# Last attention: one head's product at a time, and the weighing of the values in two halves

## The edit

`score`, `maximum` and `weigh` get an argument more. A round is now four parts. Each part makes a quarter of the round's products for maxima (one head each), then one head's exponent product, u = 1 ahead of u = 0; parts 2 and 3 then weigh one half of the 512 queries for both exponent tiles of the round before. The mask products of a diagonal tile follow each head's product for maxima at once, and for the exponents the second head's.

```diff
-            def score(e):
+            def score(e, u):
                 B, p, s, j, q0 = work[e]
-                if j == 0:
-                    pe.wait_ge(placed[B % 2], 64 * (B // 2 + 1))
-                if e >= E_RING:
-                    pe.wait_ge(weighted, e - E_RING + 1)
-                for u in range(2):
-                    rows = slice(u * HB, (u + 1) * HB)
-                    mm = pe.matmul(exp_ps[:, e % E_RING, u, q0:CH], kk[p % 2][u][rows, j * P:(j + 1) * P],
-                                   q[p % 2][rows, s * CH + q0:(s + 1) * CH], start=True, stop=True)
+                if u == 1:
+                    if j == 0:
+                        pe.wait_ge(placed[B % 2], 64 * (B // 2 + 1))
+                    if e >= E_RING:
+                        pe.wait_ge(weighted, e - E_RING + 1)
+                rows = slice(u * HB, (u + 1) * HB)
+                mm = pe.matmul(exp_ps[:, e % E_RING, u, q0:CH], kk[p % 2][u][rows, j * P:(j + 1) * P],
+                               q[p % 2][rows, s * CH + q0:(s + 1) * CH], start=True, stop=True)
+                if u == 1:
+                    return
...
-            def maximum(n):
+            def maximum(n, u):
...
+                g, r = slot(n, u), u * HB
+                if g >= M_RING:
+                    pe.wait_ge(reduced, g - M_RING + 1)
...
-            def weigh(e):
+            def weigh(e, half):
                 B, p, s, j, q0 = work[e]
...
+                first, last = max(q0, half * CH // 2), (half + 1) * CH // 2
+                if first >= last:
+                    return
                 for u in range(2):
                     at, r = ((2 * p + u) * QT + j) * (D3 + 1), j % 2 * HB + 32 * u
-                    mm = pe.matmul(out_ps[r:r + 32, q0:CH], v_all[:, at:at + 32], weights[:, e % PW_RING, u, q0:CH],
-                                   start=(j < 2), stop=(j >= SB * s + SB - 2), skip_group_check=True)
-                mm.then_inc(used, 1)
+                    mm = pe.matmul(out_ps[r:r + 32, first:last], v_all[:, at:at + 32], weights[:, e % PW_RING, u, first:last],
+                                   start=(j < 2 and half == 0), stop=(j >= SB * s + SB - 2), skip_group_check=True)
+                if half == 1:
+                    mm.then_inc(used, 1)
...
-                if i < BATCHES:
-                    half = (before[i] + before[i + 1] + 1) // 2
-                    maxima(before[i], half)
-                    score(2 * i)
-                    score(2 * i + 1)
-                    maxima(half, before[i + 1])
-
-                    if before[i] == TOTAL3 and before[i - 1] < TOTAL3:
-                        turn(NB3 - 1)
-                if i >= 1:
-                    weigh(2 * i - 2)
-                    weigh(2 * i - 1)
+                slots = round_slots(before[i], before[i + 1]) if i < BATCHES else []
+                for part in range(4):
+                    maxima(slots, part, 4)
+                    if i < BATCHES:
+                        score(2 * i + part // 2, 1 - part % 2)
+                    if i >= 1 and part >= 2:
+                        weigh(2 * i - 2, part - 2)
+                        weigh(2 * i - 1, part - 2)
+                if i < BATCHES and before[i] == TOTAL3 and before[i - 1] < TOTAL3:
+                    turn(NB3 - 1)
```

More of the change, by code:

```diff
@@ L719, in maximum @@
                 width = (t + 1) * P if ck == s else CH
[L720 to L727, removed]
+                g, r = slot(n, u), u * HB
+                if g >= M_RING:
+                    pe.wait_ge(reduced, g - M_RING + 1)
+                mm = pe.matmul(max_ps[:, g % M_RING, 0:width], q[p % 2][r:r + QROWS, (SB * s + t) * P:(SB * s + t + 1) * P],
+                               kk[p % 2][u][r:r + QROWS, ck * CH:ck * CH + width], start=True, stop=True)
                 if ck == s:
-                    for u in range(2):
-                        pe.matmul(max_ps[:, slot(n, u) % M_RING, t * P:width], k["ident16"][:, :], k["causal16"][:, :],
-                                  start=False, stop=True, skip_group_check=True).then_inc(max_ready, 1)
+                    mm = pe.matmul(max_ps[:, g % M_RING, t * P:width], k["ident16"][:, :], k["causal16"][:, :],
+                                   start=False, stop=True, skip_group_check=True)
+                mm.then_inc(max_ready, 1)
             def turn(B):
@@ L738, in turn, with round_slots, maxima @@
                              k["ident"][:, :]).then_inc(max_ready, 1)
-            def weigh(e):
+            def weigh(e, half):
                 B, p, s, j, q0 = work[e]
-                if j == 0 and B:
-                    pe.wait_ge(emitted, B)
-                pe.wait_ge(weighted, e + 1)
+                if half == 0:
+                    if j == 0 and B:
+                        pe.wait_ge(emitted, B)
+                    pe.wait_ge(weighted, e + 1)
+                first, last = max(q0, half * CH // 2), (half + 1) * CH // 2
+                if first >= last:
+                    return
                 for u in range(2):
                     at, r = ((2 * p + u) * QT + j) * (D3 + 1), j % 2 * HB + 32 * u
-                    mm = pe.matmul(out_ps[r:r + 32, q0:CH], v_all[:, at:at + 32], weights[:, e % PW_RING, u, q0:CH],
-                                   start=(j < 2), stop=(j >= SB * s + SB - 2), skip_group_check=True)
-                mm.then_inc(used, 1)
[L751 to L754, removed]
+                    mm = pe.matmul(out_ps[r:r + 32, first:last], v_all[:, at:at + 32], weights[:, e % PW_RING, u, first:last],
+                                   start=(j < 2 and half == 0), stop=(j >= SB * s + SB - 2), skip_group_check=True)
+                if half == 1:
+                    mm.then_inc(used, 1)
+            def round_slots(first, last):
+                return [(n, u) for n in range(first, last) for u in range(3) if u < 2 or n in turn_after and n < TOTAL3 - 1]
+            def maxima(slots, part, parts):
+                for n, u in slots[len(slots) * part // parts:len(slots) * (part + 1) // parts]:
+                    if u < 2:
+                        maximum(n, u)
+                    else:
                         turn(turn_after[n])
@@ L781, in _ @@
                 ends.setdefault(min(after, BATCHES), []).append(n)
-            maxima(0, before[0])
+            maxima(round_slots(0, before[0]), 0, 1)
             for i in range(BATCHES + 1):
-                if i < BATCHES:
-                    half = (before[i] + before[i + 1] + 1) // 2
-                    maxima(before[i], half)
-                    score(2 * i)
-                    score(2 * i + 1)
-                    maxima(half, before[i + 1])
-                    if before[i] == TOTAL3 and before[i - 1] < TOTAL3:
-                        turn(NB3 - 1)
-                if i >= 1:
-                    weigh(2 * i - 2)
-                    weigh(2 * i - 1)
+                slots = round_slots(before[i], before[i + 1]) if i < BATCHES else []
[8 more added lines that the diff above has]
+                    turn(NB3 - 1)
                 for n in ends.get(i, []):
```

## What the kernel has to compute

```python
def attention(x, w_attn, w_proj):            # per head, T tokens, 16 channels
    q, k, v = split(x @ w_attn)
    att = (q @ k.T) / sqrt(16)
    att = where(causal, att, -inf)
    att = softmax(att)
    return (att @ v) @ w_proj
```

## Where the time went without the edit

| what | before |
|---|---|
| time, median of three runs | 2787.83 us |
| profiled execution, its time | 2793.85 us |
| profiled execution, span of its slowest core | 2792.1 us |
| the last attention's reductions, first to last start | 1586.0 to 2461.8 us |
| TensorE busy in 2100 to 2200 us | 95.80 us |
| ScalarE busy in 2100 to 2200 us | 66.22 us |
| reductions for maxima, count and mean | 1152, 640 ns |
| exponentials, count and mean | 576, 952 ns |

### One profiled run, no edit

One profiled execution on the slowest core, in us unless ns is written; L12 is line 12 of the kernel. 1 busy time (PEld: TensorE's weight loads), 2 busy tenths in 40 slices (PEclk: granted clock), 3 DMA queues, 4 the chain that ended last, 5 costly groups with the idle time before them and its releaser, 6 DMA issues. The chain is left out here.

```text
span 2792.1 us, 38931 instructions; the slowest of 8 cores (2773.4 to 2792.1 us)
## 1 busy us (share of the span) xinstructions
PE 2356.4 (84%) x13161; PEld 1248.3 (45%) x13161; DVE 2015.0 (72%) x3797; ACT 1494.1 (54%) x2755; POOL 809.7 (29%) x602
## 2 busy tenths in 40 slices
PE   4989956888887688777978789999999999977898
PEld 3767732333333235555756333333333333323565
DVE  5767765999999976555556578778888887646443
ACT  4867844555555444444720335556666666634564
POOL 2233223878888840000054420000000000012442
PEclk9999977888888999999989779799999999988999
DMA  3000001322222300000000330001001000025552
GB/s 107 2 2 2 2 24 35 99 80 80 80 80 80 93 14 1 1 1 1 1 9 1 69 124 29 3 5 51 9 7 54 5 5 5 26 70 167 168 151 63
DMA packets 61464, 126.16 MB, mean 45 GB/s; under 512 B 11004, under 2 KB 39012, under 8 KB 55588
## 3 DMA queue, kind: packets, MB, share of 16 engines
q1 hardware_dynamic: 60548, 112.99, 13.7%
q0 software_dynamic: 720, 10.68, 1.0%
HBM read 96.97 MB, written 23.27 MB: 43 GB/s over the span
## 5 line engine op out<-in xcount | busy, mean ns | idle before, releaser
L830 DVE TENSOR_REDUCE l3s_part_max<-l3s_max_ps 128x1 f32<-128x512 f32 (+3 forms) x1152 | 674.5, 640 | 189.4 <-PE l3s_max_ps L724 124.1
L814 ACT ACTIVATE l3s_weights<-l3s_exp_ps 128x1024 f32<-128x1024 f32 (+1 forms) x576 | 517.8, 952 | 377.0 <-PE l3s_exp_ps L696 237.0
L2471 PE MATMUL ss_y_ps<-ss_hc,ident 128*128 128x512 f32 x512 | 279.0, 672 | 64.6 <-DVE ss_hc L2652 32.8
L2592 POOL TENSOR_TENSOR ss_drive<-ss_dx,ss_b_row 128x1024 f32<-128x1024 f32 x128 | 316.5, 2492 | 16.1 <-DVE ss_h L2642 15.4
L2642 DVE TENSOR_TENSOR_SCAN ss_h<-ss_decay,ss_state,ss_drive 128x512 f32<-128x512 f32 x256 | 312.7, 1263 | 0.2
L747 PE MATMUL l3s_out_ps<-l3s_weights,l_v_all 128*32 128x512 f32 (+3 forms) x2304 | 304.1, 590 | 0.0
L2535 ACT ACTIVATE ss_decay<-ss_delta,mb_a 128x512 f32<-128x512 f32 x256 | 176.4, 691 | 237.8 <-DVE ss_h L2642 237.7
L602 POOL TENSOR_TENSOR l_part<-l_q,l_k 128x512 f32<-128x512 f32 x8 | 10.2, 1272 | 842.1 <-DMA l_k<-l_ctx 842.1
L724 PE MATMUL l3s_max_ps<-l_k,l_q 48*128 48x512 f32 (+3 forms) x576 | 199.4, 501 | 45.0 <-DMA l_k<-l_part 22.3
L724 PE MATMUL l3s_max_ps<-l_part 48*128 48x512 f32 (+3 forms) x576 | 183.6, 465 | 16.2 <-DVE l3s_part_max L830 10.9
L2471 PEld LDWEIGHTS ss_y_ps<-ss_hc,ident 128*128 128x128 f32 x512 | 102.6, 210 | 195.0 <-issue 87.9
(11 more groups left out here) (370 smaller groups left out, 4566.4 us busy)
## 6 DMA issues: line engine op xcount, KB each, us to landing
ss_b_row<-ss_rows_dram SPq DMA_DIRECT2D x32, 1024.0 KB, 5.7
stu_toep_raw<-stu_spectra SPq DMA_DIRECT2D x128, 136.0 KB, 3.2
ss_c_row<-ss_rows_dram SPq DMA_DIRECT2D x40, 256.0 KB, 5.4
l_qk<-l_part POOLq DMA_DIRECT2D x4, 2048.0 KB, 15.2
stu_u_freq<-ot_u_hat SPq DMA_DIRECT2D x32, 256.0 KB, 4.3
lf_u<-stu_u_freq SPq DMA_DIRECT2D x32, 256.0 KB, 3.1
l_ctx<-l3s_out SPq DMA_DIRECT2D x128, 34.0 KB
l_part<-l_qk SPq DMA_DIRECT2D x32, 128.0 KB
```

The lines of the kernel that those rows point to most:

```text
L814: act.activation(weights[:, e % PW_RING, :, q0:CH], exp_ps[:, e % E_RING, :, q0:CH], ACT.Exp, scale=scale)\
L830: dve.tensor_reduce(part_max[:, u, t, ck:ck + 1], max_ps[:, g % M_RING, 0:width], AX, ALU.max).then_inc(reduced, 1)
L2471: mm = pe.matmul(y_ps[:, half, :], k["ident"][:, :], hc[:, g % HC_RING, half, :], start=(n == 0), stop=(n == NST - 1), skip_group_check=True)
L2592: pool.tensor_tensor(drive[:, g % U_RING, :, :], dx[:, c % 2, :, :], row, ALU.mult).then_inc(S["driven"], 1)
```

## Expected

VectorE was taken to nearly set the pace of the last attention, with TensorE the limit in the first third. Saving 40 us and losing 20 us gave net -20 us: 2768 us, range 2722 to 2815 us.

## On the chip

New time over old: 1.0603, so slower.

The changed kernel took 2959.75 and 2970.09 us (all times here are of runs in which no die of the chip was slowed as a whole; only the trace with turns alone is of a slowed run, and of it one stretch at granted clock 1.00 is used); the ratio to the kernel before is 1.0603, 95% interval 1.0523 to 1.0683. It is slower by some 170 us. The stage of the last attention, from the first reduction to the last exponential, grew from 883.7 to 1040.5 us, as a mean over the eight cores of the profiled executions. That is 156.8 us, so almost all of the loss is inside the stage.

What follows compares the result with a forecast made beforehand.

Steps and rivals of the forecast that it cites:

- VectorE's idle 0.21 us in a full round: Last attention, full rounds: spread products and halved weighing remove most of VectorE's 0.21 us; about 190 rounds save 40 us.
- 0.19 us more of weighing in a round: TensorE, 288 rounds: two half weighings cost 1.26 instead of 1.07 us, up to 55 us if none is hidden.
- the broken overlap: Diagonal tiles: mask products over all rows stand between the two heads' products and break their overlap; no gain expected.
- The early third: First third, granted clock 0.85: TensorE is the limit, added weighing shows; about 100 rounds lose 0.2 us, 20 us.
- The rival of the prediction: Extra weight loads and changes make TensorE the limit in every round, 0.19 us each: about 2825 us; slower given 0.26.

Runs made afterwards that it cites:

- turns alone: Against the kernel before: one head at a time for maxima off the diagonal and all exponents, weighing whole; 2831.42 to 2838.2 us, ratio 1.0161.

## Looking back

### Why the prediction was wrong

The main cause: on the diagonal tiles the change put mask products and half weighings between products that had run at the same time in the two halves of the array's rows. A round there, with masks on maxima and exponents, took 3.93 us against 3.00 us before. With all mask products left out of both kernels, the stage of the last attention differed by 47 us; with them, by 157 us. Of the 47 us, some 12 were lost at the full clock in the last pair of heads, mostly where a round holds no product for maxima and a half weighing alone parts two exponent products (a round of 2.67 us against 1.68). By an estimate, about 73 of the 157 us were lost because a core spent 279 us of the stage at half clock, 89 us before, and the other 84 us at the full clock.

- VectorE's idle 0.21 us in a full round was to be saved, 40 us over 190 rounds. This step failed: the idle time stayed at 0.21 us and the round at 2.70 us (2.69 before). VectorE was the limit by a small margin only. The added weighing (two halves at 0.57 us to the next product, against 1.00 us whole) and a pair of products of 0.43 us on its own took all of the time that TensorE had waited, and the limit passed to TensorE.
- 0.19 us more of weighing in a round was the price put on the halves. The trace gave 0.14 us in a full round. But the halves cost more than their length where the heads go in turn: with the weighing whole again in the changed kernel, it took 2875 to 2891 us instead of 2960 to 2970, while halves alone on the old order cost only 2.0%. A second weighing in the round is one more thing that stands between two products.
- On diagonal tiles the broken overlap was named and then priced at nothing ("no gain there"). This is the step with the largest error. There are 128 diagonal tiles of maxima and as many of exponents, and one round with both lost 0.93 us: 0.69 us of lost overlap, 0.10 us of mask products made singly, 0.14 us of weighing. Making the two heads' masks on the maxima together again brought nothing at the full clock (216.5 us for the 72 rounds of one pair of heads, 215.1 us in the change, 199.0 us before), but TensorE then waited 6.9 us in those rounds for buffers, 1.6 us in the change: what the maxima's masks cost by themselves stays open, and so does the share of the exponents' diagonal tiles, which no run of the changed order made for both heads together.
- The early third was to lose 20 us. There the loss was largest and, by the estimate above, mostly one of clock: 0.61 in two windows of 100 us that had 0.93 and 0.98 before. The prediction took the clock of before as given, although the time at half clock was itself an outcome of the order of the work.
- The rival of the prediction, TensorE as the limit in every round at 0.19 us each, had the right engine and the wrong rounds, and its 2825 us were too few.

What sets how long a core stays at half clock was not settled. With the change it fell on all eight cores in the early part of the stage, and two recovered after 58 us where five took 157.

### What to carry to other kernels

Before splitting a long piece of TensorE work to feed another engine, sum TensorE's own time over the round: once its wait was used up here, a finer order bought nothing. Products that overlap in different rows of the array must stay neighbours, so go through the special rounds (diagonals, masks, ends of blocks), not the plain one, and count what the new order puts between partners. Where TensorE's clock moves in the trace before, give the range of the prediction a part for it.

### What the hardware showed

The granted clock has two levels here, 0.50 and 1.00, and it fell while TensorE was recorded as busy. The timeline of the kernel after, TensorE, core 0, around a fall:

```profile
1817.34 0.49 PE L725 MATMUL l3s_max_ps<-l_k,l_q 48*128 48x512 f32 x1
1817.76 0.23 PE L728 MATMUL l3s_max_ps<-causal,ident 128*128 128x128 bf16 x1
1817.92 0.49 PE L725 MATMUL l3s_max_ps<-l_k,l_q 48*128 48x512 f32 x1
...
1818.92 0.64 PE L750 MATMUL l3s_out_ps<-l3s_weights,l_v_all 128*32 128x256 f32 x8
...
1822.00 1.08 PE L750 MATMUL l3s_out_ps<-l3s_weights,l_v_all 128*32 128x256 f32 x8
```

and a window of 15 us behind it (columns as in the windows above):

```profile
1825.00:1840.00 15.00, 15.00 (x85) 4.85 (x77) 0.00 (x0) 7.39 (x8) 0.00 (x0) 0.50 0.04 11
```

Single products, each with its own mask product, ran one after another, and then a half weighing took 1.08 us instead of 0.64. From there the clock stayed at 0.50 for 157 us, with TensorE recorded busy for 15.00 of 15 us in the window shown. In the kernel before the stretches at half clock after the stage's first 60 us lasted 3 to 31 us on this core.

The Trainium skill, "TensorE: Matmul & The Clock Gate", section "What's actually happening", has two states, 1.2 GHz for an idle engine and 2.4 GHz for a busy one. The two levels agree with the rows (0.50 and 1.00). That the low one belongs to an idle engine does not: here the records show it for an engine without a gap, though matmul ends are modelled, and the measurement decides.
